# Graph message passing with a GRU update: ScalarE fetches the last tile of every sixth packed round row by row

### What is the reference?

```python
all_msgs = jnp.einsum('nh,thd->ntd', h, message_W) + message_b
msg = all_msgs[src, edge_type]                       # one row per edge
messages = jax.ops.segment_sum(msg, dst, num_segments=num_nodes)
gi = messages @ gru_w_ih.T + gru_b_ih
gh = h @ gru_w_hh.T + gru_b_hh
r = sigmoid(i_r + h_r); z = sigmoid(i_z + h_z); n = tanh(i_n + r * h_n)
out = layernorm(h + (1.0 - z) * n + z * h)
```

### What does the change do?

A constant FETCH_EVERY = 6 names the rounds r = 17, 23, ..., 95: 14 of them. In such a round POOL gathers 15 tiles, not 16; the last tile of group 2 comes from ACT. ACT fetches its 128 rows one at a time, each with a transfer of its own (512 bytes, one partition) into the empty slot 16. The row numbers come through registers: a TENSOR_LOAD fills 16 or 8 registers from `fetch_index`, and for each row one register instruction (ISA) works out the address and one DMA fetches the row. The 128 rows are spread over the six rounds that end in the fetch round: 24 in each of five rounds (16 behind the tanh, 8 behind the copy `loops`), and the last 8 in the fetch round itself, behind the tanh. The row numbers are kept as rows of `w_ih_rows`, which is free by then (one copy by ACT in round 8), and SP brings the row that is next into one of two places in `bias_part[0]`, one small transfer for each fetched tile. PE waits for `fetched` ahead of that tile's matmul. ACT's packed rounds are no longer a hardware loop but written out.

The core of the diff:

```diff
+    FETCH_EVERY = 6
+    FETCH_AHEAD, FETCH_BEHIND = 16, 8
+    FETCH_ROUNDS = tuple(range(EARLY + FETCH_EVERY, LAST, FETCH_EVERY))
+    FETCH_SLOT = (ROUND - 1) % ROW_TILES
+    FETCH_STEP = FETCH_EVERY * ROUND // ROW_TILES
+    FETCH_TILE = GROUPS[2] - 1
...
+        fetch_src = w_ih_rows[:, 0, :].bitcast(I32)
+        fetch_index = bias_part[0][0:1, :].bitcast(I32).rearrange("o (s e) -> o s e", e=P)
...
+            def load_fetch_index(m):
+                row = (m + 1) * FETCH_STEP + 1
+                sp.dma_start(fetch_index[0:1, m % 2, :], fetch_src[row:row + 1, :]).then_inc(fetch_index_in[m % 2], 16)
...
                 for r in range(EARLY + 1, LAST):
                     round_(r)
+                    m = (r - EARLY) // FETCH_EVERY + 1
+                    if fetches(r - 1) and m < len(FETCH_ROUNDS):
+                        sp.wait_ge(tiles_done[2], r)
+                        load_fetch_index(m)
...
-                    for k in range(start, start + n):
+                    for k in range(start, start + n - (c == 2 and fetches(r))):
                         a = column(r, k)
                         gather(rows[:, k, :], src_T[:, a:a + 1], gathered_last[k] if r == LAST else gathered[c])
...
-                pool.wait_ge(tiles_done[2], EARLY)
+                pool.wait_ge(tiles_done[2], FETCH_ROUNDS[-1] + 1)
                 gather(rows[:, SPARE_SLOT, :], src_T[:, SPARE_COL:SPARE_COL + 1], gathered_last[SPARE_SLOT])
...
+                    if n == 0:
+                        act.wait_ge(fields_ready, 1)
+                        copy(fetch_src[0:ROWS, :], src_words[:, FETCH_SLOT * P:(FETCH_SLOT + 1) * P]).then_inc(fetch_src_ready, 1)
...
+            def fetch_rows(r, behind):
+
+                m, step = divmod(r - EARLY - 1, FETCH_EVERY)
+                if m >= len(FETCH_ROUNDS) or behind and fetches(r):
+                    return
+                a = step * (FETCH_AHEAD + FETCH_BEHIND) + behind * FETCH_AHEAD
+                n = min(FETCH_BEHIND if behind else FETCH_AHEAD, P - a)
+                if step == 0 and not behind:
+                    act.wait_ge(fetch_index_in[m % 2], (m // 2 + 1) * 16)
+                _, numbers = nc.values_load_multi_w_load_instructions(
+                    fetch_index[0:1, m % 2, a:a + n], engines=[act.engine], min_val=0, max_val=NODES - 1,
+                    skip_runtime_bounds_check_because="row numbers, as the gathers take them")
+                for p, number in enumerate(numbers, a):
+                    act.dma_start(rows[p:p + 1, SPARE_SLOT, :], x[ds(number, 1), :]).then_inc(fetched[m % 2], 16)
...
                 finish_n(r - LAG - 1)
+                fetch_rows(r, 0)
                 for c in range(3):
                     act.wait_ge(tiles_done[c], r + 1)
...
                     if c == 1:
                         copy_loops(r)
+                        fetch_rows(r, 1)
...
-                each_round(act, round_, packed_round)
+                for r in range(EARLY + 1):
+                    round_(r)
+                for r in range(EARLY + 1, LAST):
+                    packed_round(r)
...
-                return (EARLY - 2) * EARLY_GROUPS[c] + (r - EARLY + 1) * GROUPS[c]
+                left_out = (r - EARLY) // FETCH_EVERY if c == 2 else 0
+                return (EARLY - 2) * EARLY_GROUPS[c] + (r - EARLY + 1) * GROUPS[c] - left_out
...
+                    slot = start + k
+                    if fetches(r) and c == 2 and k == FETCH_TILE:
+                        m, slot = (r - EARLY) // FETCH_EVERY - 1, SPARE_SLOT
+                        pe.wait_ge(fetched[m % 2], (m // 2 + 1) * P * 16)
```

More of the change, by code:

```diff
@@ L64, in gnn_kernel @@
     SAMPLE = 16
+    FETCH_EVERY = 6
[4 more added lines that the diff above has]
+    FETCH_TILE = GROUPS[2] - 1
+    assert FETCH_EVERY * ROUND % ROW_TILES == 0 and (FETCH_EVERY - 1) * (FETCH_AHEAD + FETCH_BEHIND) + FETCH_BEHIND == P
     REACH = (P + SPAN + SAMPLE) // SAMPLE
@@ L303, in gnn_kernel @@
         fields_copied = sem("fields_copied")
+        fetch_src_ready = sem("fetch_src_ready")
+        fetch_index_in = [sem(f"fetch_index_in{s}") for s in range(2)]
+        fetched = [sem(f"fetched{s}") for s in range(2)]
         tiles_first_ready = sem("tiles_first_ready")
@@ L396, in gnn_kernel, with fetches @@
         assert offset_lots[-1][1] + offset_lots[-1][2] == SPARE_TILE + 1
+        def fetches(r):
+            return isinstance(r, int) and r in FETCH_ROUNDS
         def load_flag(engine):
@@ L558, in _ @@
                     round_(r)
+                sp.wait_ge(fetch_src_ready, 1)
+                sp.wait_ge(bias_in, PARTS * 16)
+                for m in range(2):
+                    load_fetch_index(m)
                 for r in range(EARLY + 1, LAST):
                     round_(r)
+                    m = (r - EARLY) // FETCH_EVERY + 1
+                    if fetches(r - 1) and m < len(FETCH_ROUNDS):
+                        sp.wait_ge(tiles_done[2], r)
+                        load_fetch_index(m)
                 load_x(last, NODE_LAST)
@@ L1571, in sum_tiles @@
                         pe.wait_ge(gathered_last[start + k], 16)
+                    slot = start + k
+                    if fetches(r) and c == 2 and k == FETCH_TILE:
+                        m, slot = (r - EARLY) // FETCH_EVERY - 1, SPARE_SLOT
+                        pe.wait_ge(fetched[m % 2], (m // 2 + 1) * P * 16)
                     last = nc.tensor.matmul(agg[c][:, ds(offs[c][k] * TYPES, CODES)],
-                                            place[:, start + k, :],
+                                            place[:, slot, :],
                                             onehot[c][:, k, :], start=False, stop=True, skip_group_check=True)
```

### Where does the old version spend its time?

How to read it: one execution, slowest core, us unless ns; L and a number is a source line. 1 busy time by engine, 2 the same in 40 slices (tenths; PEclk the granted TensorE clock), 3 DMA queues, 4 the chain that set the end, 5 groups by cost and what they waited for, 6 DMA issues and landing times.

```text
span 2003.5 us, 30615 instructions
## 1 busy us (share of the span) xinstructions
PE 1303.8 (65%) x7169; PEld 1026.9 (51%) x7266; DVE 1215.8 (61%) x4563; ACT 536.3 (27%) x1314; POOL 1497.3 (75%) x1592
## 2 busy tenths in 40 slices
PE   2766676666666766666666666666666666666666
PEld 1655554545455545554545455555455555555554
DVE  7887475656565656565656565656565556555556
ACT  2324422222222222222222222222222222222222
POOL 7777777777777777777777777777777777777774
PEclk9978788888787888787888887878888878888888
DMA  5222222222222222222222222222222222222221
GB/s 127 60 61 64 59 63 61 65 61 65 62 65 61 65 61 64 61 65 62 65 62 64 62 63 62 63 62 64 62 64 62 64 62 63 62 64 63 64 62 45
DMA packets 96955, 128.00 MB, mean 64 GB/s; under 512 B 31248, under 2 KB 71119, under 8 KB 96862
## 3 DMA queue, kind: packets, MB, share of 16 engines
q0 software_dynamic: 50560, 103.65, 19.8%
q1 hardware_dynamic: 46104, 23.06, 4.2%
q10 hardware_dynamic: 198, 0.00, 0.0%
HBM read 120.15 MB, written 6.40 MB: 63 GB/s over the span
## 4 chain that ended last, share of the span: by engine, by line
POOL 64%; issue 22%; DVE 9%; PE 3%; ACT 1%; DVEq 0%; DMA 0%; ACTq 0%
POOL rows L620 64%; DVE onehot L1085 1%; PE agg L1572 1%; DVE work L1248 1%; DVE codes L1245 1%; DVEq L1092 0%; PE msg L1599 0%; DVE root_a L1155 0%; DVE messages_T L1101 0%; PE turn L1662 0%; ACT sums_room L685 0%; DVE rstd L1157 0%; PE turn L1654 0%; ACT agg L685 0%; ACT work L685 0%
## 5 line engine op out<-in xcount | busy, mean ns | idle before, releaser
L620 POOL DMA_INDIRECT rows<-in_x_dram,src_T x1545 | 1461.8, 946 | 474.1 <-issue 469.6
L1572 PE MATMUL agg<-onehot,rows 128*128 128x128 f32 x3090 | 520.9, 330 | 561.6 <-DMA rows<-in_x_dram,src_T 557.9
L1572 PEld LDWEIGHTS agg<-onehot,rows 128*128 128x128 f32 x3090 | 467.0, 235 | 605.5 <-issue 604.5
L1599 PE MATMUL msg<-sums_room,w_type 128*128 128x320 f32 (+1 forms) x1552 | 425.2, 428 | 12.9 <-issue 11.0
L1130 DVE SCALAR_TENSOR_TENSOR sums_room<-turn,x_turned 128x128 f32<-128x128 f32 x696 | 145.6, 281 | 419.3 <-PE turn L1618 419.3
L1599 PEld LDWEIGHTS msg<-sums_room,w_type 128*128 128x128 f32 x1552 | 291.7, 196 | 116.9 <-issue 19.0
L685 ACT ACTIVATE sums_room<-agg 128x512 f32<-128x512 f32 x293 | 174.0, 594 | 424.9 <-PE agg L1572 424.6
L1085 DVE TENSOR_TENSOR onehot<-code_T,codes 128x640 f32<-128x640 f32 (+1 forms) x294 | 244.5, 860 | 17.3 <-PE agg L1572 17.3
L685 ACT ACTIVATE x_turned<-cnt 128x128 f32<-128x128 f32 x97 | 26.8, 276 | 619.9 <-PE msg L1601 608.5
L685 ACT ACTIVATE agg<-zeros_f 128x512 f32<-128x512 f32 x294 | 176.5, 601 | 9.3
L1633 PE MATMUL gates<-w_hh_T,x_T 128*128 128x384 f32 x194 | 128.6, 762 | 29.6 <-issue 29.4
(11 more groups left out here) (211 smaller groups left out, 1029.9 us busy)
## 6 DMA issues: line engine op xcount, KB each, us to landing
rows<-in_x_dram,src_T POOLq DMA_INDIRECT x1545, 2.5
x_next<-in_x_dram SPq DMA_DIRECT2D x97, 64.0 KB
out_dram<-out_tile SPq DMA_DIRECT2D x97, 64.0 KB
x_tile<-in_x_dram SPq DMA_DIRECT2D x96, 64.0 KB
work<-in_dst_dram SPq DMA_DIRECT2D x1, 609.4 KB
work<-in_src_dram SPq DMA_DIRECT2D x1, 609.4 KB
work<-in_edge_type_dram SPq DMA_DIRECT2D x1, 609.4 KB
w_type<-in_L_gnn_message_W_dram SPq DMA_DIRECT2D x1, 512.0 KB
```

The lines of the kernel that those rows point to most:

```text
L620: nc.gpsimd.indirect_dma_start(out=to, out_offset=None, in_=x[:, :], in_offset=bass.IndirectOffsetOnAxis(ap=index, axis=0),).then_inc(done ...
L1572: last = nc.tensor.matmul(agg[c][:, ds(offs[c][k] * TYPES, CODES)], place[:, start + k, :], onehot[c][:, k, :], start=False, stop=True, sk ...
L1599: nc.tensor.matmul(msg[:, 0:cols], w_type[:, t, :], sums[:, t, 0:cols], start=t == 0, stop=False, skip_group_check=True)
```

### What were the times without the change?

| | |
|---|---|
| median of 3 runs | 2007.17 us (2006.41 to 2007.94) |
| the profiled execution | 2005.24 us |
| its span in the profile | 2003.5 us |
| busy share PE / DVE / ACT / POOL | 65% / 61% / 27% / 75% |
| granted TensorE clock, mean of the span | 0.845 of full speed |

### What was predicted before the run?

POOL's issuing of gathers was taken to bound the kernel: 14 fewer at 1.248 us give -17.5 us, everything else costs 0, so 2007.17 - 17.5 = 1989.7 us, with a range from 1986.5 to 2003 us.

### Faster or slower?

New time over old: 0.992, so faster.

The changed kernel took 1990.39 us (median of 4 runs, 1989.58 to 1992.28) beside 2006.79 us for the kernel before. The ratio is 0.992, 95% interval 0.9903 to 0.9937. Timed again in more rounds it was 1988.99 beside 2005.62 us, ratio 0.9917 (0.9903 to 0.993). The forecast was 1989.7 us.

What follows compares the result with a forecast made beforehand.

Steps and rivals of the forecast that it cites:

- What bounds the kernel: POOL issues gather after gather, 1.248 us each, and hardly waits for anyone: 4.2 us for PE in the whole run.
- What is removed: On POOL, 14 gathers at 1.248 us each, 17.5 us, all on the path that sets the end.
- The price of a row: On ACT, register instruction plus transfer cost 0.38 us a row, ends 0.34 and 0.72; register loads 1.10 and 0.68 us.
- The fit into the stretches: ACT's fetching fits its idle stretches: 7.2 us into 7.33 behind the tanh, 3.7 into 5.0 behind `loops`.
- My sign for it: In rounds with 24 rows, ACT's idle time behind the tanh falls from over 7 us to near 0.
- The point at which ScalarE becomes the bound: ACT keeps up with POOL's 118.6 us per six rounds up to 0.50 us a row; slower rival beyond, chance 0.13.
- six times 7.5 = 45 us of old work: ACT's work besides fetching in six rounds: each 19.9 us round less idle stretches of 7.33 and 5.01 us.
- The slack of 9.5 us: Between PE and POOL: PE could run some 9.5 us late before POOL would notice.
- The transfers beside the gathers: Rows' transfers slow POOL's gathers by 0; the rival that most of the gain comes back, about 2003 us, had 0.08.
- The other parts: ACT's extra copy, SP's 14 small transfers, PE's wait for `fetched` and ACT written out cost 0.
- The Trainium skill's 512 cycles for a transfer: On ACT, 0.43 us per transfer at 1.2 GHz, so 0.55 a row, about 2085 us; slower rival's chance 0.13.

Runs made afterwards that it cites:

- the run with 256 rows: Against the changed kernel, ScalarE fetches every row twice, 256 in each six rounds, the second time to a place nobody reads; 2206.61 us, ratio to before 1.0996.
- 216 rows: Against the changed kernel, every row behind the tanh is fetched twice, 88 rows more in each six rounds; 2034.46 us, ratio to before 1.0148.
- the kernel with SP's slow loads: Against the changed kernel, SP also fetches 21 tiles, one every fourth round, in lots of 11 and 28 rows; 2287.93 us, ratio to before 1.1416.
- the one without: Against the kernel with SP's slow loads, SP's lots are 8 and 32 rows, so every load starts at a multiple of 8 words; 1964.38 us, ratio to before 0.9789.

### Why was the prediction right, and where it was not?

- **What bounds the kernel**: right. POOL's list sets the time as long as the helpers keep up. Four kernels with 0, 14, 28 and 35 gathers fewer lie at 1.0, 0.992, 0.983 and 0.979 of before, and those with the same list and other work around it lie at 1.000.
- **What is removed**: 14 x 1.248 = 17.5 us. The measured differences are 16.4 and 16.6 us, and the intervals (12.6 to 19.5 us by the first, 14.0 to 19.5 by the second) hold 17.5. In the first profile POOL's last gather starts 18.2 us earlier and the span is 16.1 us shorter; the rest is the tail, most of it with the clock of PE, as shown above. That the forecast of 1989.7 us is only 0.7 from the measured 1990.39 is partly luck: it starts from a median of 2007.17 us, 0.4 above that of the comparison, and takes off 1.1 us more than was measured.
- **The price of a row**: forecast 0.38 us, measured 0.385. The parts were less good than the sum: the transfer 0.213 and not 0.25, the register instruction 0.037 and not 0.046, and a MOVE of 0.029 that I had not known of. The time between instructions is longer than the two times 0.04 that I took. One error outweighs the other, so that the sum fits to 0.005 us is luck; that it fits at all comes from the choice of the nearest row, two SP transfers into one partition. The register loads: 16 at 1.19 (forecast 1.10), 8 at 0.72 (0.68).
- **The fit into the stretches**: right, and as tight as forecast. My sign for it was ill chosen, since the idle time in the profile does not fall when an engine issues transfers.
- **The point at which ScalarE becomes the bound**: mis-sized. The step that failed is "six times 7.5 = 45 us of old work". It took all that was not idle in a round with room as work, but in a late round its short waits shrink; the run with 256 rows gives 36.0, and with it the sum for 216 rows comes within 4 us of the measured time. It put the point at 0.50 us where it is at 0.56 by that sum, on the safe side.
- **The slack of 9.5 us**: used rightly for the forecast, where the sum was below POOL's, but in the expectation for 216 rows I let it cover a lateness that grows with every six rounds, and it can't.
- **The transfers beside the gathers**: taken at 0; measured 1 ns a gather at most, and as much with no transfers at all.
- **The other parts** (program written out, SP's index loads, PE's new wait): 0, as forecast. None of PE's waits in the changed profile is for a fetched row. One row is misread in that paragraph: group 2 starts at 1024.94, not at 1023.7, which leaves more room and changes nothing.

The Trainium skill's 512 cycles for a transfer (page "DMA: Bandwidth & Descriptors", section "Why a DMA increments its semaphore by 16 and not by 1"), by which a row would have cost 0.55 us and the kernel would have been slower, are not what this chip showed: a row's transfer took 0.213 us on ACT's queue.

### What carries over to other kernels?

When one queue's issue sets the pace, its unit price times the number of units taken off it is the gain, as long as each helper's sum over a whole period stays below the queue's. Make that sum from work and not from all that isn't idle: most short waits for other engines are gone once the helper is late (5.5 us of old work in a heavy round, not 7.5). Then allow for the waits that stay: the kernel with SP's slow loads took 93.1 us for four rounds where SP's work was 84.6. And a helper's idle stretch is worth nothing by its length, only by what it can issue in it, so price one unit from the nearest form in the trace first.

### What did the hardware show that I had not expected?

- Loading registers from on-chip memory depends on where the numbers start. Starts at multiples of 8 words: 0.72 us for 8, 1.19 for 16, and 1.32 for 11. Other starts: 2.47 us for 11, 2.73 for 12, 3.46 for 16. The kernel with such starts lost 282 us, the one without gained 43. The two kernels differ in the lots' sizes too; the durations of the loads are the direct evidence. None of the slow starts was a multiple of 4 words, so no run says whether 4 would do.
- A transfer of one row (512 bytes into one partition) with its address from a register takes 0.213 us on ACT's queue and 0.228 on SP's. ACT's queue moved 3782 packets, 198 before, so two for each row. What the second one carries the profile doesn't say.
- The clock of the last round's weight matmuls differs from execution to execution of the same kernel: 3.69 us at full clock, 5.29 at 0.72.
